# Who begins the finished block's store and loads: ScalarE in place of SyncE

### What does this kernel compute?

```python
def _L0_gnn_ref(x, edge_index, W, att_src, att_dst, bias):
    h = (x @ W).reshape(N, HEADS, HEAD_DIM)
    e = leaky_relu(a_src[src] + a_dst[dst], 0.2)
    m = segment_max(e, dst, num_segments=N)
    e = exp(e - m[dst])
    denom = segment_sum(e, dst, num_segments=N)
    msg = (e / denom[dst])[:, :, None] * h[src]
    return segment_sum(msg, dst, num_segments=N) + bias
...
x = x + gnn(layernorm(x))
x = x + ffn(layernorm(x))      # ffn: LSTM of 256 units, 2 logits, prefix and suffix sums
```

### Which lines change?

In the graph steps, with the step called `ahead` but not in the finale, `fin_store` (the store of block i - 1 to `x_new`) and `fin_load` (the loads of block i) leave SyncE's order. ScalarE carries them out right behind `messages(i, m)`, its scaling of the rows of step i, and before `fin_turned(i - 1)`. Their waits go with them. The finale keeps SyncE's versions.

```diff
@@ SyncE
                 def step(i, m, k):
                     edges(i + 3, m + 3)
                     numbers(i + 3, m + 3)
-                    if m > 0:
-                        fin_store(i - 1, (m + 5) % 2)
-                    fin_load(i, m)
                     state_out(i + 1, m + 1)
                     state_in(i + 2, m + 2)
                     acc_out(i, m)
@@ ScalarE
+                def fin_store(j, slot):
+                    act.wait_ge(xn_ready, j + 1)
+                    act.sem_inc(waited, 1)
+                    act.wait_ge(xn_stored, 16 * j + 16)
+                    act.sem_inc(waited, 1)
+                    first = unit(act, 2, j, NW - 1) * WIN
+                    act.dma_start(x_new[bass.ds(first, WIN), :], xf[:, slot, :]).then_inc(xn_stored, 16)
+
+                def fin_load(j, slot):
+
+                    after(act, y_ready, j)
+                    act.sem_inc(waited, 1)
+                    after(act, xn_stored, 16 * j)
+                    act.sem_inc(waited, 1)
+                    after(act, acc_stored, 16 * j)
+                    act.sem_inc(waited, 1)
+                    first = unit(act, 2, j, NW - 1) * WIN
+                    act.dma_start(xf[:, slot, :], x[bass.ds(first, WIN), :]).then_inc(fin_in, 16)
+                    act.dma_start(done_acc[:, slot, :], node_acc[bass.ds(first, WIN), :]).then_inc(fin_in, 16)
+
                 def step(i, m, k):
                     messages(i, m)
+                    if m > 0:
+                        fin_store(i - 1, (m + 5) % 2)
+                    fin_load(i, m % 2)
                     if m > 0:
                         fin_turned(i - 1)
                     shrinkage(i + 1, m + 1)
@@
                 def ahead(i, m, k):
                     messages(i, m)
+                    fin_store(i - 1, (m + 5) % 2)
+                    fin_load(i, m % 2)
                     fin_turned(i - 1)
                     shrinkage(i + 1, m + 1)
                     whole(i + 1, m + 1)
```

### Where does the old version spend its time?

One profiled execution on the slowest core, in us unless ns is written; L12 is line 12 of the kernel. 1 busy time (PEld: TensorE's weight loads), 2 busy tenths in 40 slices (PEclk: granted clock), 3 DMA queues, 4 the chain that ended last, 5 costly groups with the idle time before them and its releaser, 6 DMA issues. The chain is left out here.

```text
span 915.2 us, 31448 instructions
## 1 busy us (share of the span) xinstructions
PE 732.1 (80%) x10691; PEld 642.2 (70%) x10691; DVE 707.7 (77%) x2164; ACT 532.7 (58%) x1508; POOL 407.9 (45%) x448
## 2 busy tenths in 40 slices
PE   6852467778687887768877978787999999999997
PEld 4641356667576776556666757666999999999957
DVE  5756487878778787778787878774788888888876
ACT  2440245554444456455444446546888888888893
POOL 2037777777777777777777776401000000000000
PEclk9975678888879999888788979999999999999999
DMA  7795455555555555555555555411000000000004
GB/s 184 236 213 125 125 141 148 151 145 145 143 144 155 150 141 148 143 144 151 139 152 147 145 147 139 108 46 30 10 21 17 17 17 19 13 17 17 6 3 141
DMA packets 78764, 98.00 MB, mean 107 GB/s; under 512 B 23804, under 2 KB 65341, under 8 KB 78653
## 3 DMA queue, kind: packets, MB, share of 16 engines
q0 software_dynamic: 19968, 56.26, 24.1%
q1 hardware_dynamic: 56116, 38.22, 15.7%
q10 hardware_dynamic: 2570, 2.34, 0.9%
HBM read 79.27 MB, written 17.49 MB: 106 GB/s over the span
## 5 line engine op out<-in xcount | busy, mean ns | idle before, releaser
L543 POOL DMA_INDIRECT work<-node_table,src_p x416 | 398.8, 959 | 178.8 <-issue 124.6
L808 PE MATMUL bank<-work 128*128 128x260 f32 x832 | 248.8, 458 | 2.4 <-DVE work L1079 2.2
L1606 PE MATMUL bank<-h,w 128*128 128x62 f16 (+2 forms) x7168 | 226.5, 193 | 5.5 <-DVE h L1829 4.0
L1606 PEld LDWEIGHTS bank<-h,w 128*128 128x128 f16 x7168 | 223.0, 98 | 9.1 <-issue 6.4
L808 PEld LDWEIGHTS bank<-work 128*128 128x128 f32 x832 | 184.9, 231 | 38.8 <-DVE work L1079 2.6
L627 ACT ACTIVATE shrink<-dm 128x4 f32<-128x4 f32 x26 | 5.3, 205 | 187.2 <-DVE acc L1086 168.8
L1590 POOL MEMSET arena<- 128x2 f32 x1 | 0.1, 101 | 240.3 <-DVE arena L1918 240.3
L640 ACT ACTIVATE work<-work,prob_a 128x65 f32<-128x65 f32 x416 | 102.5, 367 | 3.4 <-issue 3.3
L834 PE MATMUL bank<-yT,wihT 128*128 128x125 f32 x800 | 98.5, 277 | 1.5 <-ACT yT L652 0.9
L1079 DVE TENSOR_TENSOR work<-work,bank 128x1040 f32<-128x1040 f32 x78 | 97.6, 1254 | 2.2 <-ACT bank L631 2.2
L834 PEld LDWEIGHTS bank<-yT,wihT 128*128 128x128 f32 x800 | 95.0, 192 | 3.2 <-issue 1.9
(11 more groups left out here) (250 smaller groups left out, 1068.5 us busy)
## 6 DMA issues: line engine op xcount, KB each, us to landing
work<-node_table,src_p POOLq DMA_INDIRECT x416
done_acc<-node_acc SPq DMA_DIRECT2D x27, 127.0 KB
acc<-node_acc SPq DMA_DIRECT2D x26, 130.0 KB
node_acc<-acc SPq DMA_DIRECT2D x26, 130.0 KB
xf<-in_x SPq DMA_DIRECT2D x27, 125.0 KB
x_new<-xf SPq DMA_DIRECT2D x27, 125.0 KB
node_acc<-arena SPq DMA_DIRECT2D x5, 568.8 KB
arena<-in_x SPq DMA_DIRECT2D x5, 560.0 KB
```

Of the source, the lines that this page charges most:

```text
L543: pool.indirect_dma_start(out=gath[t][:, i, :], out_offset=None, in_=table, in_offset=bass.IndirectOffsetOnAxis(src_p[t][:, i:i + 1], 0)). ...
L808: last = pe.matmul(agg_p, onehot[:, i, :], gath[m % 3][:, i, 0:MSG], start=(i == 0), stop=(i == TILES - 1))
L1606: last = pe.matmul(dest[:, s - slots[0], ca:cb], w16[:, wpart, kk, 128 * m:128 * m + 128], h16[q][:, part, kk, ca:cb], start=False, stop=f ...
```

### How fast was the old version?

| | |
|---|---|
| time, median of 3 runs | 917.13 us (912.34 to 917.64) |
| the profiled execution | 917.15 us, its span 915.2 us |
| preparation, until the first gather | 0 to 56.8 us |
| gathers of the graph steps, first to last start | 56.8 to 583.2 us |
| finale and LSTM | to 915.2 us |
| busy: TensorE / VectorE / ScalarE / GpSimd | 732.1 / 707.7 / 532.7 / 407.9 us |
| of the whole span | 80% / 77% / 58% / 45% |

### Did it help?

The edit hardly moved the run time (-0.38%).

The changed kernel took 912.08 us (median of 20 runs, 910.17 to 916.66), the kernel before on the same chips 915.57 us (20 runs, 911.07 to 921.93). The ratio is 0.9962, 95% interval 0.9947 to 0.9978: faster by 0.38%, about 3.5 us. It lies in the predicted range and within 1%, but the gain is clear of noise and several times the 0.5 us that the sum gave. The range was as wide as the spread of the runs, so a gain of 3.5 us fell into it whatever its cause.

The account below looks back on a forecast made before the run. The prediction took GpSimd's row of gathers to bound the graph steps, with finale order and LSTM unchanged. It summed 917.1 - 0.5 = 916.6 us, range 911.5 to 921 us.

Parts of the forecast that it names:

- the 0.5 us that the sum gave: Whole kernel: the gain taken off in the forecast's sum, 917.1 - 0.5 = 916.6 us.
- these go at the pace of GpSimd: Graph steps: GpSimd's 416 gathers set the pace, 1.27 us each, 20.3 us a step, whoever begins three plain transfers.
- At most the last microsecond or two where GpSimd waits for somebody: Row of gathers: gain on the path about 0, at most the last microsecond or two of GpSimd's waiting.
- the finale's order is unchanged: Finale after the graph steps: its order stays as it was, like the LSTM; no gain was counted there.
- SyncE's three issues: SyncE in a graph step: store, x load and sum load hold its order for about 4.7 us.
- ScalarE was said to have room: ScalarE after its scaling: 5.00 us idle takes most of the added 4 to 5 us; under 1 us sticks out.
- VectorE's wait for the finished block's sums: VectorE in a graph step: its wait for the loaded sums, 1.94 us in one step, should vanish.
- The feared way to a slower kernel: Graph steps: ScalarE takes over 10 us a step, 25 steps lengthen by 1 us, 942 us; slower by over 1%: 0.08.
- SyncE's later transfers would start sooner: SyncE in the graph steps: its later transfers start some 4 us sooner, without shortening the row of gathers.

### Why the prediction came out as it did

**Main cause of the outcome.** The gain of 0.38% comes from SyncE, which had no slack in the graph steps. Its lap, the time of one round through its fixed order of transfers, averaged 20.52 us before the change, and GpSimd's 16 gathers of a step took 20.1. In 16 steps SyncE waited for an engine 1.0 us in all, and TensorE waited 20.6 us for edges that SyncE had begun too late. The change takes 4.7 us out of the lap; afterwards SyncE waits 82.2 us for VectorE and TensorE 1.6 us for edges. With the block's store alone moved to ScalarE the ratio was 0.9956. Beginning the edge loads in a gap of SyncE's own waiting, with the block's transfers left on SyncE, gave 0.9957. Giving SyncE nine idle register loads a step in the changed kernel took the gain away, 1.0014 (0.9977 to 1.0050), although the block's sums still came without a wait.

**The step that failed: "these go at the pace of GpSimd", and the sum of 0.5 us built on it.** That the time fell within the predicted range is the width of the range, not the reasoning. The prediction divided the time from the first to the last gather by their number, found 20.3 us a step, and took GpSimd to be the bound since it hardly waited. It hardly waited because three buffers of gathered rows stood between it and a computation that was slower by 0.4 us a step on average, most of it in two places: where the hardware loop began a new pass, SyncE's laps took 23.56 and 22.63 us, and nothing in its order could make that good. The lag, the time from a step's last gather to VectorE's copy of that step's logits, grew from 3 us to 12.3 us in step 23, and only then did it reach GpSimd, as 2.1 us in two late intervals. The rest surfaced after the last gather: the last step's logits were copied 7.7 us after that gather's start and are copied 3.7 us after it now. A long queue hides a slow consumer until it is full or the producer is done.

**"At most the last microsecond or two where GpSimd waits for somebody."** That part of the forecast was about right, 2.5 us in the row of gathers. The part behind it, 2.6 us from the last gather to the LSTM, was not in the sum: "the finale's order is unchanged" is true, but it starts from wherever the computation stands.

**Why not more.** The last step's logits are copied 6.87 us earlier (583.97 against 590.84), the LSTM starts 5.56 us earlier: 1.3 us are given back. With the lag gone TensorE runs out of work while the last step's gathers are made, and its granted clock falls. Between the copy of the logits and the next products of that step it does eight of the matmuls that add up the rows per node. These lines show it before and after (TensorE's timeline; then a view of one stretch, its columns: stretch, its length, busy us of TensorE, its weight load, VectorE, ScalarE, GpSimd; clock; DMA share; GB/s):

```profile
593.23 2.02 PE L808 MATMUL bank<-work 128*128 128x260 f32 x8
593.20:595.30 2.10, 2.04 (x9) 1.44 (x8) 2.00 (x5) 2.10 (x5) 0.00 (x0) 1.00 0.28 73
```

```profile
584.33 0.40 PE L793 MATMUL bank<-ident,slog 128*64 128x128 f32 x1 [3.63 <-DVE slog L1047]
...
586.38 3.83 PE L830 MATMUL bank<-work 128*128 128x260 f32 x8
586.40:590.20 3.80, 3.80 (x15) 2.84 (x15) 2.08 (x5) 1.05 (x5) 0.00 (x0) 0.50 0.16 41
```

The clock was 1.00 before, the level of 2.4 GHz, and is 0.50 now, the level of 1.2 GHz; before it fell TensorE had been idle for 3.63 us. The eight matmuls take 3.83 us in place of 2.02. VectorE's wait for TensorE behind them went from 0.73 to 2.08 us, which is the 1.3 us. This is read from the traces; no run isolates it.

**What was right.** SyncE's three issues were put at 4.7 us a step; taking them out shortened the distance from its load of the node numbers to its store of the state from 6.05 to 2.47 us in one step, 1.3 of them now a wait for VectorE. ScalarE was said to have room, and has: its scaling of the rows takes 3.94 us as before, and the copy behind the new transfers still waits for TensorE (5.00 us in one step before, 2.85 in one now). The first issue even came 1.9 us before the scaling's end, where the prediction had it half a microsecond behind. VectorE's wait for the finished block's sums, 8.8 us over 8 of the 16 steps, is gone, as foretold, and did not bring the gain: it was gone too with nine idle register loads a step in SyncE, where the gain was lost, and with the block's transfers put ahead of the edge loads, where the kernel took 1024.9 us. The feared way to a slower kernel, ScalarE held up for over 10 us a step, did not come: its three issues take 3 us.

**What would have shown it.** The prediction noted that SyncE's later transfers would start sooner and stopped there. SyncE's list of waits in the kernel before names two landings and almost no engine. An engine that begins the transfers and that no other engine keeps waiting has no slack, and its lap has to be set beside that of the engine taken for the bound: 20.5 against 20.1.

### What carries over to other kernels?

An engine that runs without a pause need not be the only bound where buffers stand behind it: measure the lag of its consumer in an early and a late step, and if it grows, look for the loop that is longer or that cannot catch up after a delay. Count the engine that only begins transfers as one of the loops; if its waits name landings and no engine, shorten its lap by moving one transfer elsewhere, or by putting independent ones into its round-trip waits. Once its lap is under the bound, more relief brings nothing (one transfer moved 0.9956, all three 0.9962), and the order inside the lap can cost far more than its length (1.118 with the edge loads put behind the finished block's transfers).

### What did the runs show of the hardware?

- A DMA that stands behind 16 activations in ScalarE's program was begun at 386.27 us, 1.9 us before the last of them ended at 388.17. The Trainium skill, page "Perfetto Trace Analysis", section "Sequencer Loop", says that the sequencer pushes engine instructions into a queue and starts executing control instructions itself. The trace agrees: this DMA, whose semaphores had been met, overtook the activations ahead of it.
- Beginning the block's store took 0.53 us on ScalarE and 0.34 us on SyncE; beginning the load of its sums 0.28 and 0.29 us.
- One register load of an entry of the unit table cost SyncE 0.54 us (8.32 - 4.02 us over 8 of them).
- In the kernel before, SyncE lost 3.8 and 3.4 us where the hardware loop began its next pass (5.05 and 4.65 us between two issues that are else 1.25 apart). VectorE sat idle there for some 3.2 us. Why is not shown.
- TensorE's clock was 0.50 after 3.63 us without work, and eight matmuls took 3.83 us; at a clock of 1.00 they took 2.02.
